# A transformer stack with routed experts on one core: token part, table and expert part of the MoE stage in one program, normalisations on ScalarE, scratch cleared during the first FFN

### What does this kernel compute?

```python
x = x + 0.5 * ffn(layernorm(x))        # ternary weights plus low rank, relu squared, hidden size 1024
x = x + gla(layernorm(x))              # gated linear attention, 2 heads of 128, inner layernorm
x = x + 0.5 * ffn(layernorm(x))
x = x + 0.5 * moe(layernorm(x))        # below
x = x + attention(layernorm(x))        # 16 heads of 16 channels
x = x + 0.5 * moe(layernorm(x))

def moe(x):                            # 8 routed experts, 2 shared experts, D = 256, H = 128
    logits = x @ router_w + router_b
    gates = softmax over each token's two highest logits, 0 elsewhere
    expert(x, w1, w3, w2) = (silu(x @ w1) * (x @ w3)) @ w2
    return sum_e gates[:, e] * expert_e(x) + sum_s shared_s(x)
```

### What does the change do?

It touches four places.

1. The MoE stage: `prepare` takes the router and shared weights only; the routed weights are loaded, split on ScalarE (high) and GpSimd (low) in twelve parts, one part in each of the first twelve sequences. Dispatch, table and experts are one program without barriers. The dispatch loop is skewed by one sequence: step b holds the router and places of b and the shared experts of b-1. The second low part (`al[:, 1]`) goes from VectorE to GpSimd, between the two halves of a sequence's sends. Normalising goes to ScalarE as scale and bias. Rings of results grow from 2 to 3.
2. Behind an expert's last row only the 4 payload words of 512 rows are zeroed, not 260 words.
3. The whole scratch `expert_rows` (70,144 rows of 1,040 bytes, 72.9 MB) is written with zeros on the SyncE queue during the first FFN, and the stage waits for it.
4. GLA: both normalisations (layer and inner) go from VectorE to ScalarE, with `offset = -mean * rstd` made once.

```diff
@@ prepare, also in ffn_stage(..., scratch) @@
+                nc.vector.scalar_tensor_tensor(core.offset[:, :, 0], core.mv[:, :, 0], -1.0, core.rstd[:, :, 0], ALU.mult,
+                                               ALU.mult)
...
+                    cleared = scratch.rows.rearrange("(p n t) d -> p n (t d)", p=P, t=TILES)
+                    for i in range(CLEAR):
+                        part = slice(left * i // CLEAR, left * (i + 1) // CLEAR)
+                        sp.dma_start(cleared[:, part, :], bcast(zeros[:, :].unsqueeze(1), [P, part.stop - part.start, TILES * ROW])
+                                     ).then_inc(clear_done[i], 16)
+                    for i in range(CLEAR):
+                        sp.wait_ge(clear_done[i], 16)
@@ moe_stage, TensorE @@
-            for b in range(B):
-                hidden(b, 0)
-                if b:
-                    output(b - 1, 1)
-                hidden(b, 1)
-                if b + 1 < B:
-                    transpose(b + 1)
-                output(b, 0)
-                places(b)
-            output(B - 1, 1)
+                    for b in range(B + 1):
+                        small = router(b) if b < B else none
+                        if b < B:
+                            pe.wait_ge(xl_ready, b + 1)
+                        if b:
+                            hidden(b - 1, 0, small)      # waits for place_taken of b - 1; up to 2 small after each
+                        rest(small)
+                        if b >= 2:
+                            output(b - 2, 1, none)       # waits for low1_ready of b - 2
+                        if b + 1 < B:
+                            transpose(b + 1)
+                        if b:
+                            hidden(b - 1, 1, none)
+                        small = places(b) if b < B else none
+                        if b < B:
+                            pe.wait_ge(chosen_ready, b + 1)
+                            pe.wait_ge(seen_ready, b + 1 + (b == B - 1))
+                            if b:
+                                pe.wait_ge(act_ready, 2 * b - 1)
+                        if b:
+                            output(b - 1, 0, small)
+                        rest(small)
+                    output(B - 1, 1, none)
@@ moe_stage, GpSimd @@
+                    for b in range(B):
+                        if b < len(routed):
+                            weight_low(b)
+                        pool.wait_ge(second_ready, b + 1)
+                        pool.wait_ge(payload_ready, b + 1)
+                        pool.wait_ge(index_ready, b + 1)
+                        for r in range(TOP_K):
+                            for t in range(TILES):
+                                nc.gpsimd.indirect_dma_start(
+                                    scratch.rows, bass.IndirectOffsetOnAxis(ap=idx[:, b % RB, r, t:t + 1], axis=0),
+                                    rows[:, b % RB, r, t, :], None).then_inc(sent[b % RB], 16)
+                            if r == 0 and b:
+                                low_of(b - 1)            # al[:, 1] = act - high, then low1_ready
@@ moe_stage, ScalarE @@
+                                op = nc.scalar.activation(rows[:, b % RB, 0, t, 0:DM], core.x[:, n, :], ACT.Identity,
+                                                          bias=core.offset[:, n, :], scale=core.rstd[:, n, :])
@@ gla_stage, ScalarE; the VectorE versions are removed @@
+                def o_norm(b):
+                    act.wait_ge(o_off, b + 1)
+                    for t in range(NC):
+                        op = nc.scalar.activation(og[:, t, :], og[:, t, :], ACT.Identity, bias=off[:, t:t + 1],
+                                                  scale=ors[:, t:t + 1])
```

More of the change, by code:

```diff
@@ L39, in __init__ @@
         self.rstd = sb("ln_rstd", [P, n, 1])
+        self.offset = sb("ln_minus_mean_rstd", [P, n, 1])
         self.eps = sb("ln_eps", [P, 1])
@@ L393, in ffn_weights, with ffn_stage @@
     return x_loaded
-def ffn_stage(core, w, name, x_loaded=None):
+def ffn_stage(core, w, name, x_loaded=None, scratch=None):
     nc, s = core.nc, core.sem
@@ L409, in ffn_stage @@
         own = Stats(core, name + "_own")
+        CLEAR = 4
+        zeroed = s(name + "_zeroed")
+        clear_done = [s(f"{name}_cleared{i}") for i in range(CLEAR)]
     else:
@@ L430, in ffn_stage @@
         stats = Stats(core, name)
+        if fresh:
+            zeros = core.sbuf("zeros", [P, TILES * ROW], F32, ctx)
         with nc.Block() as block:
@@ L438, in _ @@
                         sp.sem_inc(x_ready, core.batches // X_PARTS)
+                    sp.wait_ge(zeroed, 1)
+                    left = scratch.rows.shape[0] // (P * TILES)
+                    cleared = scratch.rows.rearrange("(p n t) d -> p n (t d)", p=P, t=TILES)
[5 more added lines that the diff above has]
+                        sp.wait_ge(clear_done[i], 16)
             @block.tensor
@@ L524, in _ @@
                 pool.sem_inc(low_ready, 2)
+                if fresh:
+                    nc.gpsimd.memset(zeros[:, :], 0.0).then_inc(zeroed, 1)
                 def body(b, before, more):
@@ L612, in prepare @@
     sqrt_ready, gained, high = s(name + "_sqrt_ready"), s(name + "_w_gained"), s(name + "_w_high")
+    recip_ready = s(name + "_recip_ready")
     gains = [len(part) > 3 for part in parts]
@@ L641, in _ @@
                 dve.wait_ge(sqrt_ready, 1)
-                nc.vector.reciprocal(core.rstd[:, :, 0], core.rstd[:, :, 0])
+                nc.vector.reciprocal(core.rstd[:, :, 0], core.rstd[:, :, 0]).then_inc(recip_ready, 1)
+                dve.wait_ge(recip_ready, 1)
+                nc.vector.scalar_tensor_tensor(core.offset[:, :, 0], core.mv[:, :, 0], -1.0, core.rstd[:, :, 0], ALU.mult,
+                                               ALU.mult)
                 for i, (src, hi, lo, *factors) in enumerate(parts):
@@ L670, in __init__ @@
         self.rows = nc.dram_tensor("expert_rows", (EXPERTS * region + TOKENS, ROW), F32).ap()
-        self.ranked = nc.dram_tensor("ranked_rows", (TOP_K * tokens + 2 * TOKENS, DM), F32).ap()
+        self.ranked = nc.dram_tensor("ranked_rows", (TOP_K * tokens + 3 * TOKENS, DM), F32).ap()
 def whole_numbers(core, name, ctx, patterns):
@@ L703, in moe_stage @@
     REGION, NT = dispatch_sizes(T)
+    LIM = T // TOKENS
+    RB, XB, XR, YR, META = 3, 3, 3, 3, 4
     with ExitStack() as ctx:
@@ L708, in moe_stage, with weight_parts @@
         rw = core.sbuf("router_w_hi_lo", [P, KT, 2, EXPERTS], F32R, ctx)
-        parts = [(a["router_w"].rearrange("(k p) e -> p k e", p=P), rw[:, :, 0, :], rw[:, :, 1, :])]
-        for kind, lo, hi in (("routed", 0, 4), ("routed", 4, 8), ("shared", EXPERTS, E)):
+        def weight_parts(kind, lo, hi):
             src = slice(lo, hi) if kind == "routed" else slice(0, SHARED)
[L712 to L717, removed]
+            parts = [(a[f"{kind}_{n}"][src].rearrange("e (k p) h -> p (e k) h", p=P),
+                      *(w13[:, i + j, KT * lo:KT * hi, :] for j in range(2))) for n, i in (("w1", 0), ("w3", 2))]
+            return parts + [(a[f"{kind}_w2"][src].rearrange("e h d -> h e d"), w2h[:, lo:hi, :], w2l[:, lo:hi, :])]
+        prepare(core, name, [(a["router_w"].rearrange("(k p) e -> p k e", p=P), rw[:, :, 0, :], rw[:, :, 1, :])]
+                + weight_parts("shared", EXPERTS, E))
+        routed = [part for e in range(0, EXPERTS, 2) for part in weight_parts("routed", e, e + 2)]
         own, limit, tile_no, rank_no, dest, trash = whole_numbers(core, name, ctx, [
             ([EXPERTS], [[REGION, EXPERTS]], 0, 0),
-            ([T // TOKENS], [[TOKENS, T // TOKENS]], 0, 0),
+            ([LIM], [[TOKENS, LIM]], 0, 0),
             ([NT], [[1, NT]], 0, 0),
@@ L723, in moe_stage @@
             ([TOP_K, TILES], [[T, TOP_K], [P, TILES]], 1, 1),
-            ([2, TILES], [[TOKENS, 2], [P, TILES]], TOP_K * T + 1, 1)])
+            ([YR, TILES], [[TOKENS, YR], [P, TILES]], TOP_K * T + 1, 1)])
         seen = core.sbuf("seen", [P, 2, EXPERTS], F32, ctx)
@@ L728, in moe_stage @@
         tail = core.sbuf("tail_rows", [P, EXPERTS], mybir.dt.int32, ctx)
[L729 to L734, removed]
@@ L1072, in table_phase @@
-def table_phase(core, name, tables, kept, tab, tail):
-    nc, s = core.nc, core.sem
-    own, limit, tile_no = tables
-    seen, earlier = kept
-    B = core.batches
-    T = B * TOKENS
-    REGION, NT = dispatch_sizes(T)
-    LIM = T // TOKENS
-    with ExitStack() as ctx:
-        ps = core.psum(name + "_ps", [P, EXPERTS], ctx)
-        n = core.sbuf("count", [P, EXPERTS], F32, ctx)
+        zero = core.sbuf("zero_payload", [P, TILES, ROW - DM], F32, ctx)
+        arena = core.sbuf("rows", [P, RB * TOP_K * TILES * ROW], F32, ctx)
@@ new lines, in moe_stage @@
+        rows = arena[:, :].rearrange("p (b r t d) -> p b r t d", b=RB, r=TOP_K, t=TILES)
+        xr = arena[:, 0:XR * TILES * ROW].rearrange("p (b t d) -> p b t d", b=XR, t=TILES)
```

(121 more changed lines are left out.)

967 lines of the change are left out of this document (485 added, 482 removed).

### What does the profiler show before the change?

The page is one execution under the profiler, slowest core; times in us unless marked ns, Lnnn a source line. Parts: engine busy times, 40 slices in busy tenths (PEclk is TensorE's granted clock), DMA queues, the critical chain, the costliest instruction groups (busy, mean ns, idle before and its releaser), DMA issues. The chain is left out here.

```text
span 3786.0 us, 72003 instructions
## 1 busy us (share of the span) xinstructions
PE 3116.3 (82%) x24192; PEld 2385.3 (63%) x24192; DVE 2532.5 (67%) x5327; ACT 1820.2 (48%) x3241; POOL 1623.3 (43%) x1347
## 2 busy tenths in 40 slices
PE   5999688888699969969607999999999995996990
PEld 4888577777588858858504555555555553885880
DVE  5666477778567667746475677777777774775662
ACT  2444344444355544436403666666666664543660
POOL 1656222222266635547652333333333332553775
PEclk9999799999899978879857999999999997987995
DMA  3000000000000022256443423323323321123658
GB/s 112 0 0 0 16 1 0 0 0 0 1 0 0 0 71 74 74 174 197 161 153 88 105 75 89 103 75 92 100 75 95 97 75 48 69 74 127 197 179 287
DMA packets 204552, 292.07 MB, mean 77 GB/s; under 512 B 21472, under 2 KB 136560, under 8 KB 204416
## 3 DMA queue, kind: packets, MB, share of 16 engines
q1 hardware_dynamic: 149760, 189.51, 18.1%
q0 software_dynamic: 27264, 75.01, 5.2%
q10 hardware_dynamic: 27392, 25.83, 2.0%
HBM read 146.47 MB, written 143.28 MB: 77 GB/s over the span
## 5 line engine op out<-in xcount | busy, mean ns | idle before, releaser
L1945 DVE TENSOR_REDUCE neg_max_sb<-s_ps 128x1 f32<-128x512 f32 x1024 | 692.8, 687 | 292.1 <-PE s_ps L1672 270.8
L1835 ACT ACTIVATE prob_sb<-s_ps 128x512 f32<-128x512 f32 x1024 | 602.1, 600 | 394.5 <-PE s_ps L1684 375.2
L1592 POOL TENSOR_TENSOR prob_sb<-prob_sb,band_sb 128x520 f32<-128x520 f32 (+1 forms) x256 | 284.9, 1113 | 715.5 <-ACT prob_sb L1835 715.5
L529 POOL TENSOR_TENSOR f_sq_lo_sb<-f_sq_sb,f_sq_hi_sb 128x512 fp32r<-128x512 f32 x256 | 329.0, 1293 | 350.6 <-ACT f_sq_hi_sb L504 350.5
L1684 PE MATMUL s_ps<-q_stack_sb,k_stack_sb 128*128 128x512 f32 x1024 | 450.7, 441 | 7.9 <-ACT prob_sb L1835 7.6
L1672 PE MATMUL s_ps<-k_stack_sb,q_stack_sb 96*128 96x512 f32 x1024 | 426.5, 419 | 32.4 <-DMA k_stack_sb<-qk_scratch 22.1
L1280 POOL DMA_INDIRECT ranked_rows<-m_y_gated_sb,slot_dest_sb x312 | 323.1, 1036 | 187.1 <-issue 98.0
L946 POOL DMA_INDIRECT expert_rows<-rows_sb,row_index_sb x256 | 256.4, 1002 | 247.7 <-DVE row_index_sb L1045 175.4
L1684 PEld LDWEIGHTS s_ps<-q_stack_sb,k_stack_sb 128*128 128x128 f32 x1024 | 193.0, 189 | 256.8 <-ACT prob_sb L1835 130.2
L499 ACT ACTIVATE f_relu_sb<-ffn_hp_ps 128x512 f32<-128x512 f32 x256 | 153.2, 598 | 314.5 <-PE ffn_hp_ps L452 313.9
L1705 PE MATMUL pv_ps<-prob_sb,v_ones_sb 128*32 128x512 f32 x2048 | 273.6, 606 | 0.9 <-POOL prob_sb L1592 0.9
(11 more groups left out here) (346 smaller groups left out, 7841.5 us busy)
## 6 DMA issues: line engine op xcount, KB each, us to landing
expert_in_sb<-expert_rows SPq DMA_DIRECT2D x78, 520.0 KB, 4.0
qk_scratch<-qk_hi_sb SPq DMA_DIRECT2D x128, 256.0 KB
q_stack_sb<-qk_scratch SPq DMA_DIRECT2D x128, 192.0 KB, 4.1
k_stack_sb<-qk_scratch SPq DMA_DIRECT2D x128, 192.0 KB, 4.3
token_results_sb<-ranked_rows SPq DMA_DIRECT2D x32, 512.0 KB, 6.3
token_results_sb<-ranked_rows ACTq DMA_DIRECT2D x32, 512.0 KB, 6.5
qk_scratch<-qk_lo_sb SPq DMA_DIRECT2D x64, 256.0 KB
expert_rows<-zero_rows_sb ACTq DMA_DIRECT2D x16, 520.0 KB, 5.4
```

The lines of the kernel that those rows point to most:

```text
L529: nc.gpsimd.tensor_tensor(sql[:, j, :], sq[:, j % 2, :], as_f32(sqh[:, j, :]), ALU.subtract).then_inc(low_ready, 1)
L1592: nc.gpsimd.tensor_tensor(pr, pr, bcast(band[:, off:off + hi - lo].unsqueeze(1), [P, GH, hi - lo]), ALU.mult).then_inc(band_done, 1)
L1835: nc.scalar.activation(prob[:, kt % 2, i, :], s2p[i % 2][:, :], ACT.Exp).then_inc(exp_done, 1)
L1945: nc.vector.tensor_reduce(nm[:, g % 2, 2 * (i % 2) + i // 2, qt:qt + 1], s1p[n % 2][:, :], AXIS_X, ALU.max, negate=True).then_inc(max_done, 1)
```

### How fast was the old version?

| what | value |
|---|---|
| time, median of 3 runs | 3783.32 us (3781.46 to 3794.49) |
| the profiled execution's own time | 3788.02 us |
| its span in the profile | 3786.0 us |
| mean granted clock of TensorE | 0.923 of full speed |
| busy over the span: PE, DVE, ACT, POOL | 82%, 67%, 48%, 43% |
| GLA stage, 480 to 900 us: PE, DVE, ACT busy | 346.58, 328.85, 174.29 us of 420 |
| first FFN, 100 to 400 us: PE busy, moved by DMA | 281.39 us of 300, 0 GB/s |
| POOL subtraction of 128x512 (line 529), mean of one | 1293 ns |

### What did the forecast say?

Limits: VectorE's chain in GLA, TensorE's throughput in the dispatch loop, TensorE idle at the MoE seams. Terms -32 (GLA), -70 (seams), +16 (loop), 0 (clearing) sum to -86 us: 3697 us, range 3620 to 3775.

### Faster or slower?

New time over old: 1.0023, so close to no change.

The changed kernel takes 3794.62 us (median of 18 runs) against 3785.28 us before (median of 19): a ratio of 1.0023, 95% interval 1.0016 to 1.003. The change makes the kernel slower by 0.2%, where 2.3% faster had been forecast. The profiled execution of the changed kernel has a span of 3800.1 us at a mean granted clock of 0.924; it was 0.923 before.

What follows compares the result with a forecast made beforehand.

Steps and rivals of the forecast that it cites:

- the first seams: MoE stage start, TensorE idle 20 us and more while all weights load; fewer bytes ahead of the loop: -15 us, twice.
- the second seams: Between dispatch and experts, TensorE works 7.9 of 40 us; one program and 16 bytes zeroed per row: -20 us, twice.
- The loop was to grow by 8 us a stage: Dispatch loop: a step goes from about 14.4 us to about 15 us; +8 us a stage, +16 us.
- The wait itself was foreseen: Dispatch loop: GpSimd's low part ends about 8 us after the place matmuls, TensorE wants it after about 5 us.
- The skew's "perhaps 5 us": Dispatch loop: skewing by one sequence adds a step of perhaps 5 us.
- GLA was to give 32 us: GLA: normalisations leave VectorE, 4.0 us each; half counted, 2 us over 16 sequences: -32 us.
- The clearing was to cost nothing: First FFN: clearing 72.9 MB at 277 GB/s takes 263 us, beneath about 345 us: 0 us.
- The way to the other side that was named: Dispatch loop: late low part costs 4 us a step, clock falls, +75 us a stage, GLA gains nothing: 3863 us; slower 0.07.

Runs made afterwards that it cites:

- the four experiments: Changed kernel with subtraction ahead of sends 3731.45 us, that plus zeroing issued by SyncE 3737.64 us, subtraction on VectorE 3752.74 us; old kernel with subtraction on GpSimd 3913.44 us.

### Why the forecast missed

Forecast was 3697 us, a gain of 86 us; measured was a loss of 9 us.

The main cause of the measured outcome is one placement: in the dispatch loop GpSimd's subtraction for the second shared expert stands behind four row sends, and TensorE waits 2.7 us for it in nearly every step. With that subtraction moved ahead of the sends, and nothing else changed, the kernel took 3731.45 us against 3781.18 us for the kernel before on the same chip, 1.3% faster; put alone into the old kernel the same placement made it 132 us slower. So without it the change would have won about 50 us. The other 36 us of the forecast gain were missing for reasons of their own, told below: by the forecast's own terms about 19 us in GLA, 11 us in the first seams and 20 us in the second seams with the loop, less 15 us that the expert part gave unforecast.

- The loop was to grow by 8 us a stage; this is the step that failed. From the first transposes to the last output it grew from 241.9 to 300.3 us and from 242.2 to 302.9 us. The wait itself was foreseen, about 3 us a step, and it came at 2.7 us. Mis-sized was what it does to a step: the forecast let a step grow only from 14.4 us to about 15 us, as if something took most of the wait up, and named only less small-matmul time at the low clock. Nothing took it up. In thirteen steps (third to sixteenth transposes, first MoE stage) the loop grew by 36 us, from a mean step of 14.7 us to one of 17.5 us: TensorE stood 36.7 us instead of 10.6 us, which is 26 us, and worked 190.4 us instead of 180.4 us, which is 10 us. The clock was at 1.2 GHz for 56.5 us of these steps and for 41.0 us of them before, so the pauses made the low clock somewhat longer; most of the loss is the standing itself. With the subtraction ahead of the sends TensorE stood 20.3 us of the same steps and worked 178.8 us, with 32 us at 1.2 GHz. While GpSimd subtracts, VectorE's comparison behind the router takes 1889 ns instead of 416 ns; no run shows that this lengthened a step, and with the subtraction on VectorE, where the comparison is back at 418 ns, the kernel was slower (3752.74 us) than with it ahead of the sends on GpSimd.
- The skew's "perhaps 5 us" was mis-sized too: from the last sequence's transposes to the last output it is 50.1 us instead of 21.3 us, with waits for GpSimd of 4.6 and 4.4 us and one of 5.8 us behind the eight transfers that ScalarE issues ahead of its silu; the two first steps give 6.5 us back.
- The seams were to give 15 and 20 us a stage. The first gave 10.1 and 9.1 us. The second gave all of the 30 us that TensorE had stood there, more than forecast, but most of it only moved: the table and the zeroing now lie in the loop's end. The second seam's gain and the loop have to be read as one stretch: 12 us less a stage were forecast, 28 and 31 us more were measured. With the subtraction moved ahead of the sends this stretch is 271.6 and 268.4 us, against 272.3 and 272.0 us before: no more than 4 us a stage are won in it even then, so this part of the forecast was too large apart from the placement.
- GLA was to give 32 us and gave about 13: a sequence takes 34.5 us instead of 35.1 us, and the start gave some more. The work did leave VectorE, as these rows of ScalarE in the changed kernel show (480 to 880 us):

```profile
L2441 ACT ACTIVATE g_og_sb<-g_og_sb,g_minus_mean_rstd_sb,g_rstd_sb 128x256 f32<-128x256 f32 x44 | 22.9, 590 | 1.3
L2450 ACT ACTIVATE xn_sb<-x_resident_sb,ln_minus_mean_rstd_sb,ln_rstd_sb 128x256 f32 x44 | 22.7, 590 | 0.0
```

  But VectorE's chain and TensorE's level matmuls hand over to each other at every level, and part of VectorE's freed time turned into waiting:

```profile
DVE g_diag_sb L2569 <- PE g_h_ps L2238: 31.0, 34, 1.2
```

  It was 9.1 us in the same 400 us before. Another part went into one multiplication of VectorE, once a sequence, which became 1.0 us longer, a mean of 1645 ns instead of 680 ns (start and duration in us, before, then after):

```profile
613.99 0.68 DVE L2530 TENSOR_TENSOR g_qp_sb<-g_qp_sb,g_f_sb 128x512 f32<-128x512 f32 x1
```

```profile
606.60 1.65 DVE L2585 TENSOR_TENSOR g_qp_sb<-g_qp_sb,g_f_sb 128x512 f32<-128x512 f32 x1
```

  It now starts while GpSimd's multiplication of the same size is running (GpSimd 606.2 to 607.7 us, VectorE 606.6 to 608.2 us), where it had started 0.4 us behind its end. Of 4.0 us taken off VectorE a sequence, 0.6 us reached the end. The forecast had read VectorE's busy share of 78% as if it bounded the stage, and counted half of the freed time as won; the waits show a chain between two engines instead.
- The clearing was to cost nothing, and costs nothing: the first FFN's hidden matmuls run from 59.2 to 390.4 us, 58.8 to 390.1 us before, while 408 GB/s are written. The forecast had it at 277 GB/s.
- The expert part, from its first transposes to its last, became 7.4 and 7.6 us shorter, which the forecast didn't have; the third buffer for results is a plausible reason, but none of the runs had it alone. Attention is 6.5 us longer with unchanged code. From the first sequence's transposes to the last one's it takes between 1044 and 1052 us in the four experiments, and it was 1047 us before and 1054 us after: a spread between executions that no part of the change was shown to cause.
- The way to the other side that was named, 4 us a step with a falling clock, was the mechanism that came, at 2.8 us a step; the forecast gave a slower kernel less than one chance in ten. It had the loop at +75 us a stage, and 58 and 61 us were measured.

### What carries over to other kernels?

An operation that moves to an idle engine takes that engine's place in the order with it. Before moving it, write down what stands ahead of it in that queue and when its reader wants it; a queue that is busy 60% can still be 5 us late. When the arithmetic gives a new wait of 3 us in every step, let the step grow by all of it, unless a row shows what takes it up. And when a gap is closed by drawing two phases into one program, measure both phases and the gap as one stretch, because what stood in the gap has to stand somewhere.

### What did the runs show of the hardware?

A VectorE instruction with two operands in SBUF was held while GpSimd ran a tensor instruction on SBUF. In the dispatch loop of the changed kernel the 128x256 comparison of two SBUF operands took a mean of 1889 ns, with GpSimd's sends alone beside it 416 ns, and it ended within 0.3 us of GpSimd's subtraction. In the GLA stage the 128x512 multiplication of two SBUF operands took 1645 ns where it started beside GpSimd's multiplication, and 680 ns where it started behind it. The Trainium skill, in "SBUF — State Buffer", section "Who interferes with whom", says that a VectorE instruction with two SBUF inputs and a GpSimd instruction that reads SBUF exclude each other for their whole length. Both cases agree. The recorded starts of the dispatch loop don't show that the first to start wins, which the same section has: VectorE's comparison starts at 1503.01 us, GpSimd's subtraction at 1503.67 us, and it is VectorE's that is held. In the GLA stage GpSimd's starts first and VectorE's is held.

From 1500 to 1600 us, in the changed kernel's loop, the granted clock fell to 1.2 GHz behind each pause of 2.7 us: it was 1.00 from 1502.3 to 1505.0 us, in the pause, and 0.51 from 1506.0 to 1509.4 us, and the eight transposes there took 1.91 us, against 1.04 us at full clock. Such a pause isn't needed for it: in the kernel before no wait of TensorE between the third and the sixteenth transposes was longer than 0.9 us, and 41 us of these 191 us were at 1.2 GHz.

Zeros written from one SBUF row of 4,160 bytes per partition to HBM ran at 407 to 409 GB/s from 80 to 220 us beside a TensorE that was 95% busy, and slowed neither it nor VectorE.
